# Two-layer attention on 8 cores: first block split into two half-key runs, weighing moved off GpSimd, and the step list reordered

**Profiler page.** How to read it: one execution, slowest core, us unless ns; L and a number is a source line. 1 busy time by engine, 2 the same in 40 slices (tenths; PEclk the granted TensorE clock), 3 DMA queues, 4 the chain that set the end, 5 groups by cost and what they waited for, 6 DMA issues and landing times.

```text
span 72.2 us, 1366 instructions; the slowest of 8 cores (70.8 to 72.2 us)
## 1 busy us (share of the span) xinstructions
PE 66.4 (92%) x478; PEld 60.7 (84%) x478; DVE 41.5 (57%) x101; ACT 39.5 (55%) x81; POOL 10.2 (14%) x21
## 2 busy tenths in 40 slices
PE   4999969799999999999999998999998999999950
PEld 4997346699999997999799997997987999999940
DVE  0000599996537917962277248942599669867050
ACT  0800556793563568355963597459946656464500
POOL 7600130049200000000000000000004264200000
PEclk9999999999999999999999999999999999999999
DMA  0845600000000000000000000000000000022202
GB/s 1 198 167 134 265 0 0 0 0 0 0 9 0 0 0 0 0 0 9 0 5 0 0 5 0 0 9 0 0 0 0 0 0 0 0 79 75 73 0 73
DMA packets 1524, 1.99 MB, mean 28 GB/s; under 512 B 173, under 2 KB 1134, under 8 KB 1518
## 3 DMA queue, kind: packets, MB, share of 16 engines
q1 hardware_dynamic: 1296, 1.77, 7.4%
q10 hardware_dynamic: 222, 0.14, 1.1%
HBM read 1.38 MB, written 0.52 MB: 26 GB/s over the span
## 4 chain that ended last, share of the span: by engine, by line
PE 80%; ACT 7%; DVE 7%; issue 2%; DVEq 0%
PE acc L400 32%; PE nat L344 10%; PE st L440 8%; PE st L370 5%; PE st L373 5%; PE st L371 5%; PE post L326 3%; PE post L419 2%; PE post L352 2%; ACT hid_f L462 2%; ACT hid L462 2%; DVE part_max L584 2%; PE post L400 2%; PE acc L309 2%; PE post L411 1%
## 5 line engine op out<-in xcount | busy, mean ns | idle before, releaser
L496 ACT ACTIVATE probs<-st 128x512 f32<-128x512 f32 x32 | 19.1, 596 | 12.3 <-PE st L371 6.3
L584 DVE TENSOR_REDUCE part_max<-nat 128x1 f32<-128x512 f32 x32 | 21.3, 686 | 4.6 <-PE nat L344 4.1
L400 PE MATMUL acc<-g_val,probs 128*128 128x129 f32 x128 | 16.9, 274 | 0.0
L400 PEld LDWEIGHTS acc<-g_val,probs 128*128 128x128 f32 x128 | 15.7, 191 | 0.0
L400 PE MATMUL acc<-v_val,probs 128*128 128x129 f32 x112 | 15.2, 275 | 0.0
L400 PEld LDWEIGHTS acc<-v_val,probs 128*128 128x128 f32 x112 | 13.9, 191 | 0.1
L370 PE MATMUL st<-theta,phi 128*128 128x256 f32 x32 | 9.1, 305 | 0.5 <-ACT theta_max L509 0.5
L731 POOL TENSOR_SCALAR first<-acc_q,factor 128x129 f32<-128x129 f32 x6 | 3.6, 614 | 39.7 <-ACT factor L512 39.7
L371 PE MATMUL st<-theta_max,phi_one 65*128 65x256 f32 x32 | 8.4, 283 | 0.0
L344 PE MATMUL nat<-phi_one,theta_max 65*128 65x512 f32 x16 | 7.0, 466 | 0.9 <-DVE part_max L584 0.7
L373 PE MATMUL st<-q,k 128*128 128x256 f32 x32 | 7.2, 305 | 0.2 <-ACT q L509 0.2
(11 more groups left out here) (69 smaller groups left out, 78.4 us busy)
## 6 DMA issues: line engine op xcount, KB each, us to landing
x_sb<-x_dram SPq DMA_DIRECT2D x2, 256.0 KB, 3.8
xt<-x_turned_dram SPq DMA_DIRECT2D x1, 512.0 KB, 3.7
out_dram<-res SPq DMA_DIRECT2D x3, 128.0 KB, 2.1
w_late<-late_dram SPq DMA_DIRECT2D x1, 192.0 KB, 3.7
out_dram<-res SPq DMA_DIRECT2D x2, 64.0 KB, 1.6
w_first<-w_dram ACTq DMA_DIRECT2D x1, 68.0 KB, 3.7
w_value<-value_dram ACTq DMA_DIRECT2D x1, 65.0 KB
```

Source lines behind the costliest of these rows:

```text
L400: last = mm(sums_of(n, c), probs[t, u][:, i, chunk(c)], value[:, 2 * u + i, :], start=clears, stop=u == units[-1] and i == 1, skip_group_c ...
L496: run(probs[t, u][:, :, :], st[n % 2][:, :].rearrange("p (m n) -> p m n", m=2), ACT.Exp).then_inc(probs_ready, 1)
L584: vec.reduce_max(part_max[:, layer, c, h:h + 1], nat[NAT_RING["nat", n]][:, :], AX.X, negate=False).then_inc(part_max_ready, 1)
```

**Starting point.**

- time, median of 3 (lowest to highest): 74.03 us (73.68 to 76.0)
- the profiled execution, its own time: 74.0 us
- span of its slowest core (all cores): 72.2 us (70.8 to 72.2)
- PE busy / DVE / ACT / POOL: 66.4 / 41.5 / 39.5 / 10.2 us
- PE's share of the chain that ended last: 80%
- granted TensorE clock, by core: 0.995 to 1.0

**Reference program.**

```python
def L0(x, w_phi, b_phi, w_theta, b_theta, w_g, b_g, w_mask, b_mask):   # x: 8 x 128 x 32 x 32, n = 1024
    xf = x.reshape(b, c, n)
    phi = einsum('dc,bcn->bdn', w_phi, xf) + b_phi[:, None]            # d = 64
    theta = einsum('dc,bcn->bnd', w_theta, xf) + b_theta
    g = einsum('dc,bcn->bnd', w_g, xf) + b_g
    attn = softmax(einsum('bnd,bdm->bnm', theta, phi), axis=-1)
    y = einsum('bnm,bmd->bnd', attn, g)
    return (einsum('cd,bnd->bcn', w_mask, y) + b_mask[:, None]).reshape(x.shape) + x

def L1(F, w1a, b1a, w1b, b1b, w2a, b2a, w2b, b2b):
    q = conv_block(F, w1a, b1a, w1b, b1b)      # 1x1 conv to 16, relu, 1x1 conv to 16
    k = conv_block(F, w2a, b2a, w2b, b2b)
    S = softmax(einsum('bcn,bcm->bnm', q, k), axis=-1)
    return F + einsum('bcm,bnm->bcn', F, S)

out = L1(L0(x))
```

**Change tried.** Block 0 of layer one becomes two half-key runs, as blocks 4 to 6 already are. Its first run is computed against the maximum of keys 0 to 511 alone, its second against the maximum of all keys. After the first run ScalarE copies the sums out, and VectorE adds them, times one factor, to the second run's sums. The same form of weighing (one factor for the first run, none for the second) replaces the two factors and GpSimd's scaling in layer two. There the second run's maximum is now cut at zero before it is spread. At the start the fold of the value weights goes ahead of the first nat matmul, and the first half of the values ahead of the third. The correction of `w_qk` moves from VectorE to GpSimd. STEPS has a new order in all of layer one and up to block 6 of layer two.

```diff
+HALVED = (0, 4, 5, 6)
+RUNS_0 = [(0, 0), (0, 1), (1, 0), (2, 0), (3, 0)]
 RUNS_1 = [(4, 0), (5, 0), (6, 0), (4, 1), (5, 1), (6, 1), (7, 0)]
-RUNS = [(t, 0) for t in range(QUARTERS)] + RUNS_1
+RUNS = RUNS_0 + RUNS_1
 RUN = {run: n for n, run in enumerate(RUNS)}
 WHOLE = 2 * QUARTERS - 1
-WEIGHED = [run for run in RUNS_1 if run[1] == 1]
-COPIED = [(t, 0) for t, h in WEIGHED]
...
 STEPS = [
-    ("st", 0, 0), "nat", "nat",
-    ("st", 0, 1), "g1", ("values", 0, 0), "nat", "nat", ("combine", 1, 0),
-    ("st", 0, 2), ("values", 0, 1), "nat", ("negmax", 1, 0),
-    ("st", 0, 3), ("values", 0, 2), "nat",
+    ("st", 0, 0), "nat",
+    ("st", 0, 1), ("negmax", 0, 1), "nat", ("values", 0, 0), "g1", "nat",
+    ("st", 0, 2), "nat", ("combine", 1, 0), ("values", 0, 1),
+    ("st", 0, 3), ("negmax", 1, 0), ("values", 0, 2), "nat",
     ("st", 1, 0), ("values", 0, 3), "nat",
-    ("st", 1, 1), ("values", 1, 0), ("turn", 0), "nat", ("combine", 2, 0),
-    ("st", 1, 2), ("values", 1, 1), ("conv", 0), "nat", ("negmax", 2, 0),
-    ("st", 1, 3), ("values", 1, 2), ("k", 0), ("q", 0), "nat",
+    ("st", 1, 1), ("values", 1, 0), "nat", ("turn", 0),
+    ("st", 1, 2), "nat", ("combine", 2, 0), ("values", 1, 1), ("conv", 0),
+    ("st", 1, 3), ("negmax", 2, 0), ("values", 1, 2), ("k", 0), ("q", 0), "nat",
     ("st", 2, 0), ("values", 1, 3), "nat",
-    ("st", 2, 1), ("values", 2, 0), ("turn", 1), "nat", ("combine", 3, 0),
-    ("st", 2, 2), ("values", 2, 1), ("conv", 1),
+    ("st", 2, 1), ("values", 2, 0), "nat", ("turn", 1),
+    ("st", 2, 2), "nat", ("combine", 3, 0), ("values", 2, 1), ("conv", 1),
     ("st", 2, 3), ("negmax", 3, 0), ("values", 2, 2), ("k", 1), ("q", 1),
     ("st", 3, 0), ("values", 2, 3), "nat",
-    ("st", 3, 1), ("values", 3, 0), "nat", ("combine", 4, 0), ("turn", 2),
-    ("st", 3, 2), ("values", 3, 1), ("conv", 2), "nat", ("negmax", 4, 0),
-    ("st", 3, 3), ("values", 3, 2), ("k", 2), ("q", 2), "nat", ("combine", 5, 0),
-    ("st", 4, 0), ("values", 3, 3), "nat",
-    ("st", 4, 1), "nat", ("combine", 6, 0), ("negmax", 5, 0), ("values", 4, 0), ("turn", 3),
-    ("st", 5, 0), ("values", 4, 1), ("conv", 3), ("negmax", 6, 0),
-    ("st", 5, 1), ("values", 5, 0), ("k", 3), ("q", 3),
-    ("st", 6, 0), ("values", 5, 1), "nat", "nat", ("combine", 4, 1),
-    ("st", 6, 1), ("values", 6, 0), "nat", ("negmax", 4, 1), "nat", ("combine", 5, 1),
+    ("st", 3, 1), "nat", ("values", 3, 0), ("turn", 2), "nat", ("combine", 4, 0),
+    ("st", 3, 2), ("values", 3, 1), "nat", ("conv", 2), ("combine", 5, 0),
+    ("st", 3, 3), ("negmax", 4, 0), ("values", 3, 2), ("k", 2), ("q", 2),
+    ("st", 4, 0), ("values", 3, 3),
+    ("st", 4, 1), ("negmax", 5, 0), "nat", "nat", ("combine", 6, 0), ("turn", 3), ("values", 4, 0),
+    ("st", 5, 0), ("conv", 3), ("values", 4, 1), ("negmax", 6, 0),
+    ("st", 5, 1), ("k", 3), ("q", 3), ("values", 5, 0),
+    ("st", 6, 0), "nat", "nat", ("combine", 4, 1), ("values", 5, 1),
+    ("st", 6, 1), "nat", ("negmax", 4, 1), ("values", 6, 0), "nat", ("combine", 5, 1),
     ("st", 4, 2), ("values", 6, 1), "nat", "nat", ("combine", 6, 1),
...
-NEGMAX = {(0, 0): 0, **{run: n + 1 for run, n in order("combine").items()}}
+NEGMAX = {(0, 0): 0, (0, 1): 1, **{run: n + 2 for run, n in order("combine").items()}}
...
+NAT_RING = banks(*(("nat", n) for n in range(4)), *filter(in_nat, STEPS))
+POST_RING = banks(("fold",), ("g0",), ("negmax", 0, 0), *filter(in_post, STEPS))
...
         def acc_left(n):
 
             t, h = RUNS[n]
-            if t < QUARTERS:
+            if t not in HALVED:
                 return x1t_ready, 2 * t + 2
-            if (t, h) in COPIED:
-                return acc_copied, COPIED.index((t, h)) + 1
-            return both_ready, 2 * WEIGHED.index((t, h)) + 2
+            if h == 0:
+                return acc_copied, HALVED.index(t) + 1
+            return both_ready, 2 * HALVED.index(t) + 2
...
         def theta_piece(t):
-
-            return min(t, 2) + 1
+            return t // 2 + 1
...
-                    queries, keys = theta_max, phi_one
+                    queries, keys = theta_max[:CI, :], phi_one[:CI, :]
...
-            for n in range(3):
-                nat_scores(n)
             fold()
+            nat_scores(0)
+            nat_scores(1)
+            g_values(0)
+            nat_scores(2)
             nat_scores(3)
-            g_values(0)
             pe.wait_ge(ident_ready, 1)
             spread_negmax(0, 0)
...
-                if (t, h) in COPIED and u == units[-1]:
+                if t in HALVED and h == 0 and u == units[-1]:
                     n = RUN[t, h]
                     act.wait_ge(acc_ready, 2 * n + 2)
-                    copy(acc_q[t - QUARTERS][:, :, :], acc[n % 2][:, :, :P + 1]).then_inc(acc_copied, 1)
+                    copy(first[HALVED.index(t)][:, :, :], acc[n % 2][:, :, :P + 1]).then_inc(acc_copied, 1)
 
             def place_negmax(t, h):
                 act.wait_ge(negmax_spread, SPREAD.index((t, h)) + 1)
                 operand, r = max_row(t, h)
+                if (t, h) == (0, 1):
+
+                    act.wait_ge(st_ready, ST[0, UNITS // 2 - 1] + 1)
                 copy(operand[r:r + 1, quart(t)], spread_bank(t, h)[r:r + 1, :QUART]).then_inc(negmax_placed[t, h], 1)
                 if h == 1:
-                    act.wait_ge(shift_ready, 2 * WEIGHED.index((t, h)) + 2)
-                    run(factor[:, t - QUARTERS, :, :], shift[:, t - QUARTERS, :, :], ACT.Exp).then_inc(factor_ready, 1)
+
+                    of = HALVED.index(t)
+                    if t == 0:
+                        act.wait_ge(own_ready, 1)
+                    less = own[:, of, :] if t == 0 else negmax[:, t, 1, :].bitcast(f32)
+                    run(factor[:, of, :], less, ACT.Exp).then_inc(factor_ready, 1)
...
             phi_with_one(1)
+            folded()
             phi_high(0)
-            folded()
             phi_high(1)
+            g_copied(0)
             place_negmax(0, 0)
-            g_copied(0)
             for name, *of in STEPS:
                 if name in part:
                     part[name](*of)
                 if (name, *of) == ("exp", 0, 0):
                     theta_high(1)
-                if (name, *of) == ("exp", 0, 3):
+                if (name, *of) == ("exp", 1, 0):
...
-                halves = range(2) if t < QUARTERS or t == WHOLE else [h]
-                dve.wait_ge(part_max_ready, 1 + max(NAT.index((layer, c + i, half_)) for i in range(2) for half_ in halves))
-                vec.reduce_max(negmax[:, t, h, :], part_max[:, layer, c:c + 2, halves[0]:halves[-1] + 1], AX.X,
-                               negate=True).then_inc(negmax_ready, 1)
-                if h == 1:
-
-                    above, below = negmax[:, t, 1, :].bitcast(f32), shift[:, q4, :, :]
-                    dve.wait_ge(negmax_ready, NEGMAX[t, h] + 1)
-                    vec.tensor_scalar(below[:, 0, :], above, 0.0, None, ALU.min).then_inc(shift_ready, 1)
-                    vec.scalar_tensor_tensor(below[:, 1, :], above, 0.0, above, ALU.min, ALU.subtract).then_inc(shift_ready, 1)
+                halves = slice(0, 2) if t not in HALVED else slice(0, h + 1) if layer == 0 else slice(h, h + 1)
+                dve.wait_ge(part_max_ready, 1 + max(NAT.index((layer, c + i, halves.stop - 1)) for i in range(2)))
+                maxima_of = part_max[:, layer, c:c + 2, halves]
+                if layer == 1 and h == 1:
+
+                    of = HALVED.index(t)
+                    vec.reduce_max(own[:, of, :], maxima_of, AX.X, negate=True).then_inc(own_ready, 1)
+                    dve.wait_ge(own_ready, of + 1)
+                    vec.tensor_scalar(negmax[:, t, h, :], own[:, of, :], 0.0, None, ALU.min).then_inc(negmax_ready, 1)
+                else:
+                    vec.reduce_max(negmax[:, t, h, :], maxima_of, AX.X, negate=True).then_inc(negmax_ready, 1)
+                if (t, h) == (0, 1):
+                    dve.wait_ge(negmax_ready, NEGMAX[0, 1] + 1)
+                    vec.tensor_tensor(own[:, 0, :], negmax[:, 0, 1, :].bitcast(f32), negmax[:, 0, 0, :].bitcast(f32),
+                                      ALU.subtract).then_inc(own_ready, 1)
+
+            def weigh(t):
+
+                of, n = HALVED.index(t), RUN[t, 1]
+                dve.wait_ge(factor_ready, of + 1)
+                dve.wait_ge(acc_copied, of + 1)
+                dve.wait_ge(acc_ready, 2 * n + 2)
+                for i in range(2):
+                    vec.scalar_tensor_tensor(both[of][:, i, :], first[of][:, i, :], factor[:, of, i:i + 1],
+                                             acc[n % 2][:, i, :P + 1], ALU.mult, ALU.add).then_inc(both_ready, 1)
...
             def finish(t):
 
-                sums = acc[RUN[t, 0] % 2]
-                dve.wait_ge(acc_ready, 2 * RUN[t, 0] + 2)
+                if t in HALVED:
+                    weigh(t)
+                    dve.wait_ge(both_ready, 2)
+                    sums = both[0]
+                else:
```

(96 more changed lines are left out.)

**Outcome.** Slower: a run takes 5.1% more time than it did.

The change made the kernel slower: the ratio to the kernel before is 1.051, 95% interval [1.0478, 1.0542], so about 77.7 us beside 74.0 us.

What follows compares the result with a forecast made beforehand. TensorE was taken to bound the kernel from the first score matmul to the last value matmul. An earlier start (0.45 us), less added transposes (0.22), plus closed holes (1.2) gave 1.4 us gained: 72.6 us, range 71.9 to 73.6.

Steps and rivals of the forecast that it cites:

- TensorE bounds the kernel from the first score matmul to the end: From 13.25 us to about 69.1 us, only an earlier start, holes or added work on TensorE move the end.
- A nat matmul takes 0.235 us: Full-rate price on TensorE, used with value and score prices to sum about 53.4 us of work in 55.8 us.
- The first score matmul comes 0.45 us earlier: At the start, two maxima instead of four precede it, moving it from 13.25 to about 12.8 us.
- The fold, the first values and the extra theta columns: Start delays set against the gain: theta's low part 0.25 us longer, first nat some 0.3 us later, values before transposes.
- The second maximum adds 0.22 us: In split block 0, the second maximum costs TensorE two more transposes, 0.22 us.
- The new order closes 1.2 us of 2.4 us of holes: On TensorE after 13.25 us, nats ahead of conv and values behind transposes recover 1.2 of some 2.4 us idle.
- The wait for the hidden layer ahead of the first conv's nat matmul: VectorE waits for ScalarE's hidden layer, so its maximum starts at 27.34 and the nat at 28.09; the order should close this.
- The count of matmuls in a window: Sign of holes on TensorE: a dense window holds 43 matmuls, the one with the first conv 38.
- Taking GpSimd out of the weighing brings nothing by itself: GpSimd was not on the chain and VectorE has slack, so moving the weighing is worth nothing.
- The strongest way to end slower: Block 0 queues on ScalarE and VectorE stall TensorE over 1 us, later holes only move: 74.8 us; slower given 0.05.
- The other half of that case: In the slower ending of 74.8 us, the new order only moves the later holes.

**Why the prediction was wrong.**

The prediction was 72.6 us, faster or within 2%, with a range to 73.6 us. The kernel took about 77.7 us, ratio 1.051. Two terms of its sum failed: the price of layer one's nat matmuls (3.9 us) and what the new order would win (0.2 us instead of 1.2).

**The main cause.** The change has a line that the prediction did not cost: layer one's nat matmuls, the ones that serve only to find the maxima, read 64 rows of their operands instead of 65. They stand alone between matmuls of 65 and 128 rows. Going from 128 rows to 64 and back, TensorE loses the overlap of weight load and matmul once on each side, 0.2 us each. The round of one nat, four score and eight value matmuls went from 1.62 to 2.00 us. The changed layer one has 12 such nats, each alone, between its first and its last score matmul; with the 64 rows that stretch took 33.3 us, with 65 it took 29.4, so 3.9 us for 12, about 0.33 each. The rest of 0.38 fell into waits that were there with 65 rows: at the turn of block 0, the nat, the turn and the first score matmul behind them took 1.06 us with 65 rows and 0.93 with 64 (core 0). Taking the 65 rows back in the changed kernel gave 73.85 us, and putting the 64 rows alone into the kernel before gave 77.66 us (ratio 1.0501). Both directions show the same, 3.9 and 3.7 us. In the second the stretch grew from 28.8 to 32.1 us; its 12 nats stand there in ten groups, two of them pairs, which is 0.33 us again for each group. A pair paid no more than a single one (0.66 us where 65 rows took 0.47), and issuing each nat as two adjacent 64-row matmuls of half the columns left the changed kernel at 77.72 us, so it is the change between neighbours that costs, and not the number of matmuls or columns. The Trainium skill, page "TensorEngine Tiling (Array Packing)", section "Key Properties", says that changing the tiling mode drains TensorE; the page's section "Available Configurations" lists 64 rows as a mode beside 128. By that rule, the trace agrees: the weight load behind each nat stood 0.24 us idle, released by nothing, in the changed kernel, and started together with its matmul instead of 0.1 us ahead. That the chip does drain there, rather than hold the loads for another reason, is the page's reading; the runs show the cost and where it sits.

**The steps of the prediction, one by one.**

- *TensorE bounds the kernel from the first score matmul to the end.* Right. Every part of the loss is in TensorE's stream; the busy time of VectorE and ScalarE hardly moved (41.5 to 41.7 and 39.5 to 40.4 us).
- *A nat matmul takes 0.235 us.* This step failed, and it made the kernel slower. The price was read from matmuls of 65 rows and used for matmuls of 64, with nothing put down for the slice of the operands. The chain had 0.43 us for such a matmul, and 0.2 us more for the one behind it. Without this miss the time would have been the 73.85 us of the changed kernel with 65 rows, still just above the range.
- *The first score matmul comes 0.45 us earlier.* Right in mechanism, too small. From ScalarE's first read of the projection to the first score matmul, on core 0, it was 5.34 us before, 4.50 after the change, and 4.32 with the change and 65 rows: 1.0 us gained. The fold, the first values and the extra theta columns cost less there than assumed: in the kernel before TensorE stood 0.55 us for VectorE's maxima ahead of one of the first nats, and with the changed start it did not wait for them.
- *The second maximum adds 0.22 us.* Too small. With 65 rows the changed kernel still needed 29.4 us for layer one, the kernel with the new order alone 28.5: splitting block 0 and weighing it cost 0.9 us, which gave back the early start. Of that, 0.22 is the two transposes. One nat matmul took 0.42 us instead of 0.23 (core 7); it began just after VectorE had read the scores in its bank. And the turn of block 0 and the score matmul behind it took 0.5 us more, since VectorE must now weigh block 0's sums (0.61 us) before it normalises them. Both fences are chains of waits at that turn, core 0; the first is the changed kernel with 65 rows, the second the kernel before with the new order alone:

```profile
22.67 0.23 PE nat L340
22.90 0.10 issue
23.00 0.50 PE post L407 x2
23.50 0.23 PE st L366
```

```profile
22.39 0.24 PE nat L344
22.63 0.22 PE post L411 x2
22.85 0.12 PE st L370
```

  The normalising itself took 1.08 us for two where it took 0.61 before, and one of the two 0.81 us where six others of the same line took 0.35. GpSimd was at work on `w_qk` from 21.17 to 22.70, which the change moved there from VectorE. The changed kernel with 65 rows, core 0, timelines of VectorE and GpSimd:

```profile
21.20 0.61 DVE L617 SCALAR_TENSOR_TENSOR both<-first,factor,acc 128x129 f32<-128x129 f32 x2 [0.79 <-PE acc L396]
...
22.04 1.08 DVE L634 SCALAR_TENSOR_TENSOR v_val<-both,rden,xt_bias 128x128 f32<-128x128 f32 x2
```

```profile
21.17 1.53 POOL L739 TENSOR_TENSOR w_qk<-w_late,w_qk 32x256 fp32r<-32x256 f32 x2 [3.67 <-ACT w_qk L559]
```

  Block 0 is also the only one whose sums the normalising now reads from SBUF (`both`) and not from PSUM (`acc`). That alone does not make it slow: of the two, the one that took 0.81 us ran while GpSimd was at work, and the other, with the same kinds of operands, began at 22.8, after GpSimd had finished, and took 0.34. The Trainium skill, page "SBUF — State Buffer", section "Who interferes with whom", says that a VectorE instruction with two SBUF inputs contends with a GpSimd instruction that reads SBUF. By that rule, the trace agrees, with 0.81 us beside 0.34. No run moved the `w_qk` correction alone, so its share of the time is not shown.

- *The new order closes 1.2 us of 2.4 us of holes.* This failed too, by its size. The new order alone gave 73.8 us, 0.2 us less (ratio 0.9969). From first to last score matmul it shortened layer one by 0.3 us and layer two by 0.6, and it lengthened the step between them by 0.6. The wait for the hidden layer ahead of the first conv's nat matmul, which looked like 2.2 us in the chain of waits, was mostly covered: TensorE had queued work in that time, and of the 3.5 us from 24.5 to 28.0 (core 0) it stood idle for 0.18. The count of matmuls in a window misled too: 5 us with the first conv held 38 before and 40 with the new order alone, at no idle time, beside 43 in a window without a conv. So three of the five that seemed to be missing were a different mix of matmuls and no hole.
- *Taking GpSimd out of the weighing brings nothing by itself.* This was not tried alone. POOL's busy time fell from 10.2 to 8.0 us, and with 65 rows the whole change gave ratio 0.9984 [0.9969, 1.0], so it cannot have brought much.
- *The strongest way to end slower: waits in block 0 between ScalarE and VectorE, 74.8 us.* The kernel did end slower, but not in this way. Waits in block 0 were there, under 1 us. The other half of that case, that the new order would only move the later holes, did come true for the most part.

The sum as measured, from 74.0 us: about 1.0 us gained at the start, 0.9 lost by the split, 0.2 gained by the order, and 3.9 us lost to the 64 rows, which gives 77.6 us beside the 77.7 measured. The first two nearly cancel, 0.1 us net where 0.45 less 0.22 was forecast; each was over twice its forecast, so that their net comes close is luck.

**What to carry to other kernels.**

Read every slice in a diff for its number of rows, not only for its work: in a dense stream of 128-row matmuls a matmul of 64 rows cost 0.4 us more than one of 65 with the same columns, when it stood alone. In such a stream keep the operand at 65 rows, the last one zeros, or put the 64-row matmuls side by side, where the price is paid once for the group. When a busy engine gets slower, count its instructions in a fixed window (37 where there were 43): the busy share of the matmuls, which stayed full, does not show it, that of the weight loads does (4.26 us of 5 where it was 4.87). But compare windows of the same mix of matmuls. A detour of the chain of waits through other engines is not a hole on the bounding engine; compare its start times with its full rate first.

**What the runs showed that I had not expected.**

- One 64-row matmul between 65- and 128-row ones costs 0.2 us ahead of itself and 0.2 us behind it (round of 2.00 us against 1.62); two adjacent ones of 256 columns take the same 0.43 us as one of 512, and two of 512 take 0.66, 0.2 more than with 65 rows.
- 65 rows beside 128 rows cost nothing: the score matmuls of layer one alternate between the two at 0.12 us each, as layer two's do with 128 rows alone.
- The profile books the lost time as busy time of PE: 71.05 us after, 66.4 before, with two more transposes.
